# Normalising stage of a graph and expert layer: rows scaled on ScalarE, double buffers, the next group's sum ahead of this group's root

## The chip, the cores and the metric

The kernel runs on one core of a Trainium2 chip. The metric is the time on the device in microseconds (us), median over runs. The core has five engines that run their own instruction lists side by side: TensorE (PE; its weight loads are shown apart as PEld), VectorE (DVE), ScalarE (ACT), GpSimd (POOL) and SyncE (SP), which here issues the transfers. They wait for each other through semaphores only.

## The reference

3125 nodes with 256 features pass through a graph convolution with a mixture of 64 experts and batch norm, a linear-attention mixer, and then a dense layer of 8 experts. The stage that is changed is the batch norm of the first branch, the sum with the other branch, and the layer norm and gate logits that the dense layer begins with:

```python
    def _layernorm(x, axis=-1, eps=1e-05):
        m = jnp.mean(x, axis=axis, keepdims=True)
        v = jnp.var(x, axis=axis, keepdims=True)
        return (x - m) / jnp.sqrt(v + eps)
    ...
            mean = jnp.mean(y, axis=0)
            var = jnp.mean((y - mean) ** 2, axis=0)
            return (y - mean) * jax.lax.rsqrt(var + BN_EPS) * gamma + beta
    ...
        xf = x.reshape(-1, Dd)
        logits = xf @ gate_w + gate_b
    ...
    x = x + _L0_gnn_ref(xn, ...) + _L0_mix_ref(xn[None], ...)[0]
    x = x + _L0_ffn_ref(_layernorm(x, axis=-1)[None], ...)[0]
```

## The kernel before

The nodes are kept on chip as 25 tiles of 125 rows (`T`) by 256 features, in five groups (`NG`) of five tiles (`U`). `r.nodes` holds the graph branch, `r.acc` the input with the mixer's result (and beta). The program is a row of stages with a barrier between them: preparing, graph and mixer, routing and experts of the graph layer, its combination, `batch_norm`, then routing, experts and combination of the dense layer.

`batch_norm` is written by hand, one list for each engine; the order in the source is the order on the engine. First VectorE subtracts the column mean of all groups (L1703), ScalarE squares (L1758), TensorE sums the squares over the rows (L1775), and a factor `spread` for each column comes of it. Then come five groups, each of these steps:

- VectorE, `residual`: `nodes` times `spread` (L1715), added to `acc` (L1717), statistics of each of five tiles (L1721), aggregated to mean and variance (L1725).
- ScalarE: the square root of the five variances (L1763).
- VectorE, `normalised`: the reciprocal (L1734), and for each tile (x - mean) times the reciprocal root into `x` (L1739). There is one buffer `x`; the operation waits until the store of the previous group's is done.
- SyncE stores `x` to `p.tokens` (L1694), which the experts gather from later.
- TensorE transposes the five tiles, two halves each, into PSUM banks 0 to 2 (L1782), two tiles to a bank.
- ScalarE copies the transposed tiles to `xT` (L1766), once all five are turned.
- TensorE multiplies them with the gate weights of 8 columns into bank 3 (L1787).
- VectorE, `keep_logits`: adds the gate's bias and keeps the logits (L1729), for group g-1 between `residual(g)` and `normalised(g)`.

The groups are a loop of the hardware on each engine. The stage `prepare` does a similar layer norm, with the scaling on ScalarE (L391) behind a reciprocal (L307) and a shift (L308) on VectorE.

Of the kernel before, what the change touches and what calls it, by code (L numbers as in the profile page):

```python
# [6 lines left out]
ALU = mybir.AluOpType  # L7
ACT = mybir.ActivationFunctionType
# [1658 lines left out]

def batch_norm(nc, d, r, q, p):
    names = ("passed loaded centred squared squares_free squared_sum step roots"
             " product sum_ready sum_stats sum_moments sum_root sum_inverse x_ready x_stored xT_ready xT_kept logits_ready logits_kept")  # L1670
    with phase(nc, "norm", names) as k:
        s, sb = k.s, k.sb
        gamma, spread = sb("gamma", [T, D]), sb("spread", [T, D])
        gate_w, gate_b = sb("gate_w", [128, DC, E_FFN]), sb("gate_b", [T, E_FFN])
        squares = sb("squares", [T, U, D])
        stats, moments, root = sb("stats", [T, U, 6]), sb("moments", [T, U, 2]), sb("root", [T, U])
        x = sb("x", [T, U, D])
# [3 lines left out]
        logit_ps = k.banks[3][0:T, 0:U * E_FFN]  # L1681
        tile3 = lambda t, i: t[:, ds(i, 1), :].rearrange("p o d -> p (o d)")
        with nc.Block() as block:
            @block.sync
            def _(sp):
                for p0, p1 in ((0, SPLIT), (SPLIT, T)):
                    sp.dma_start(gamma[p0:p1], d["gnn_gamma"].partition_broadcast(p1 - p0)).then_inc(s["loaded"], 16)
                    sp.dma_start(gate_b[p0:p1], d["ffn_gate_b"].partition_broadcast(p1 - p0)).then_inc(s["loaded"], 16)
                sp.dma_start(gate_w[:], d["ffn_gate_w"].rearrange("(c p) n -> p c n", p=128)).then_inc(s["loaded"], 16)
                sp.sem_inc(s["x_stored"], 32)  # L1690
                with sp.Fori(0, NG) as g:
                    sp.wait_ge(s["x_ready"], U * g + U)
                    for p0, p1 in ((0, SPLIT), (SPLIT, T)):
                        sp.dma_start(rows_of(p.tokens, g)[p0:p1], x[p0:p1]).then_inc(s["x_stored"], 16)  # L1694
                sp.wait_ge(s["x_stored"], 32 * NG + 32)
                sp.wait_ge(s["loaded"], 80)

            @block.vector
            def _(dve):
                five = lambda x: x[:].unsqueeze(1).broadcast_to([T, U, D])  # L1700
                group = lambda x, g: x[:, ds(U * g, U), :]
                with dve.Fori(0, NG) as g:
                    nc.vector.tensor_tensor(group(r.nodes, g), group(r.nodes, g), five(q.mean), ALU.subtract).then_inc(s["centred"], 1)  # L1703
                dve.wait_ge(s["squared_sum"], 1)
                nc.vector.tensor_scalar(spread[:], sums, 1.0 / N, None, ALU.mult).then_inc(s["step"], 1)
                dve.wait_ge(s["roots"], 1)
                nc.vector.reciprocal(spread[:], spread[:]).then_inc(s["step"], 1)
                dve.wait_ge(s["step"], 2)
                dve.wait_ge(s["loaded"], 80)
                nc.vector.tensor_tensor(spread[:], spread[:], gamma[:], ALU.mult).then_inc(s["step"], 1)  # L1710
                dve.wait_ge(s["step"], 3)

                def residual(g):

                    nc.vector.tensor_tensor(group(r.nodes, g), group(r.nodes, g), five(spread), ALU.mult).then_inc(s["product"], 1)  # L1715
                    dve.wait_ge(s["product"], g + 1)
                    nc.vector.tensor_tensor(group(r.acc, g), group(r.acc, g), group(r.nodes, g), ALU.add).then_inc(s["sum_ready"], 1)  # L1717
                    dve.wait_ge(s["sum_ready"], g + 1)
                    dve.sem_inc(s["passed"], 1)
                    for u in range(U):  # L1720
                        nc.vector.bn_stats(stats[:, u, :], tile3(r.acc, U * g + u)).then_inc(s["sum_stats"], 1)  # L1721
                    dve.wait_ge(s["sum_stats"], U * g + U)
                    dve.sem_inc(s["passed"], 1)
                    for u in range(U):
                        nc.vector.bn_aggr(moments[:, u, :], stats[:, u, :]).then_inc(s["sum_moments"], 1)  # L1725

                def keep_logits(g):
                    dve.wait_ge(s["logits_ready"], U * g + U)
                    nc.vector.tensor_tensor(p.logits[:, ds(U * g, U), :], logit_ps.rearrange("p (u n) -> p u n", u=U),  # L1729
                                            gate_b[:].unsqueeze(1).broadcast_to([T, U, E_FFN]), ALU.add).then_inc(s["logits_kept"], 1)  # L1730
# [12 lines left out]
                residual(0)  # L1743
                normalised(0)
                with dve.Fori(1, NG) as g:
                    residual(g)
                    keep_logits(g - 1)
                    normalised(g)
                keep_logits(NG - 1)

            @block.scalar
            def _(act):
                with act.Fori(0, NG) as g:
                    for u in range(U):
# [6 lines left out]
                with act.Fori(0, NG) as g:  # L1761
                    act.wait_ge(s["sum_moments"], U * g + U)
                    nc.scalar.activation(root[:], moments[:, :, 1], ACT.Sqrt, bias=r.eps[0:T, :]).then_inc(s["sum_root"], 1)  # L1763
                    act.wait_ge(s["xT_ready"], U * g + U)
                    for u in range(U):
                        nc.scalar.activation(xT[:, u], turned[u].rearrange("p (c t) -> p c t", c=DC), ACT.Copy).then_inc(s["xT_kept"], 1)  # L1766

            @block.tensor
            def _(pe):
                pe.sem_inc(s["squares_free"], U)  # L1770
                nc.tensor.matmul(sums, r.zeros[0:T, 0:T], r.zeros[0:T, 0:D], start=True, stop=False)
                with pe.Fori(0, NG) as g:
                    for u in range(U):
                        pe.wait_ge(s["squared"], U * g + u + 1)
                        nc.tensor.matmul(sums, r.ones[:], squares[:, u, :], start=False, stop=False).then_inc(s["squares_free"], 1)  # L1775
                nc.tensor.matmul(sums, r.zeros[0:T, 0:T], r.zeros[0:T, 0:D], start=False, stop=True).then_inc(s["squared_sum"], 1)
                pe.wait_ge(s["loaded"], 80)
                with pe.Fori(0, NG) as g:
                    for u in range(U):
                        pe.wait_ge(s["x_ready"], U * g + u + 1)  # L1780
                        for c in range(DC):
                            done = nc.tensor.transpose(turned[u][:, c * T:(c + 1) * T], x[:, u, c * 128:(c + 1) * 128], r.ident[0:T, 0:T])  # L1782
                        done.then_inc(s["xT_ready"], 1)
                    for u in range(U):
                        pe.wait_ge(s["xT_kept"], U * g + u + 1)
                        for c in range(DC):
                            done = nc.tensor.matmul(logit_ps[:, u * E_FFN:(u + 1) * E_FFN], xT[:, u, c, :], gate_w[:, c, :], start=c == 0, stop=c == DC - 1)  # L1787
                        done.then_inc(s["logits_ready"], 1)


# [76 lines left out]
```

## Time and profile before

| | us |
|---|---|
| median of 3 runs | 1488.6 (1487.09 to 1494.95) |
| the profiled execution | 1485.03 |
| its span, first to last instruction | 1483.3 |
| TensorE busy in the span | 1209.7 (82%) |
| VectorE, ScalarE, GpSimd busy | 693.5, 332.1, 717.1 |
| mean granted TensorE clock | 0.869 of full |
| groups of the changed stage, 1130.4 to 1177.3 of the span | 46.9 |

Busy times are sums over the whole program; a stage can be bound by another engine than the whole. Times of starts are us from the span's start. Matmuls are pipelined and their ends are modelled.

### The profile page before, as it was taken

How to read it: one execution, taken by the hardware profiler on the slowest of the kernel's cores; microseconds unless marked ns; L12 is line 12 of the kernel's file. 1: busy time of each engine (PE TensorE's matmuls, PEld its weight loads, DVE VectorE, ACT ScalarE, POOL GpSimd, SP SyncE). 2: the span in 40 equal slices, each digit the busy share in tenths (PEclk: the TensorE clock that was granted, in tenths of full speed). 3: DMA queues.
4: the chain of work that ended last, by engine and by line, in shares of the span. 5: the costliest groups of instructions: out<-in, count | busy, mean ns of one | idle time of the engine just before them, and what ended most of it. 6: DMA issues, size and time to landing. Idle time of an engine off the chain costs nothing. (4 is left out here: it accounts for less than half of the span.)

```text
span 1483.3 us, 28233 instructions
## 1 busy us (share of the span) xinstructions
PE 1209.7 (82%) x7765; PEld 1025.4 (69%) x7765; DVE 693.5 (47%) x1882; ACT 332.1 (22%) x966; POOL 717.1 (48%) x703
## 2 busy tenths in 40 slices
PE   3936996898989898973599999999486639999937
PEld 3624684687778687861499899988455529999934
DVE  5652575334241414168233323333376664656527
ACT  1620110111111111141223322332104113333310
POOL 1057577777777777500255555555200015666520
PEclk9967896898999998995699999999786559999965
DMA  6075234333333333230587898877421115232346
GB/s 133 2 251 166 73 87 153 104 96 98 102 104 105 101 104 103 72 88 0 165 252 251 269 321 254 275 259 241 116 79 36 53 61 156 71 96 71 125 107 180
DMA packets 125538, 199.43 MB, mean 134 GB/s; under 512 B 18640, under 2 KB 79978, under 8 KB 125471
## 3 DMA queue, kind: packets, MB, share of 16 engines
q1 hardware_dynamic: 88291, 108.65, 23.6%
q0 software_dynamic: 32400, 83.51, 19.2%
q10 hardware_dynamic: 4780, 6.43, 1.7%
q8 instruction: 35, 0.57, 0.2%
q14 instruction: 32, 0.26, 0.1%
HBM read 166.51 MB, written 37.03 MB: 137 GB/s over the span
## 5 line engine op out<-in xcount | busy, mean ns | idle before, releaser
L630 POOL DMA_INDIRECT graph_rows<-scaled_nodes,src_idx x391 | 399.5, 1022 | 139.6 <-issue 117.9
L997 PE MATMUL graph_psum<-graph_hot,graph_rows 128*128 128x128 f32 x1568 | 204.3, 294 | 13.1 <-DVE graph_hot L719 9.3
L997 PEld LDWEIGHTS graph_psum<-graph_hot,graph_rows 128*128 128x128 f32 x1568 | 199.9, 209 | 20.7 <-DVE graph_hot L719 11.7
L1539 PE MATMUL graph_experts_psum<-graph_experts_xT,graph_experts_w1s 128*128 128x128 f32 x1360 | 167.7, 277 | 4.4 <-DMA graph_experts_w1s<-in_gnn_w 4.4
L1539 PEld LDWEIGHTS graph_experts_psum<-graph_experts_xT,graph_experts_w1s 128*128 128x128 f32 x1360 | 159.8, 193 | 6.0 <-DVE graph_experts_xT L1457 5.3
L1549 PE MATMUL graph_experts_psum<-graph_experts_w2s,graph_experts_hidden 128*128 128x256 f32 x672 | 159.0, 380 | 0.7 <-ACT graph_experts_hidden L1507 0.7
L1431 POOL DMA_INDIRECT graph_pairs<-graph_experts_y,graph_experts_y_idx x84 | 86.4, 1029 | 124.8 <-DVE graph_experts_x_idx L1461 88.2
L1507 ACT ACTIVATE graph_experts_hidden<-graph_experts_psum,graph_experts_b1T 128x128 f32<-128x128 f32 x340 | 96.9, 368 | 222.1 <-PE graph_experts_psum L1539 221.7
L733 DVE TENSOR_SCALAR graph_base_bc<-graph_base_bc 128x1 f32<-128x1 f32 x49 | 7.5, 154 | 270.2 <-PE graph_psum L997 261.5
L1549 PEld LDWEIGHTS graph_experts_psum<-graph_experts_w2s,graph_experts_hidden 128*128 128x128 f32 x672 | 121.4, 191 | 13.8 <-issue 0.8
L1423 POOL DMA_INDIRECT graph_experts_x<-graph_tokens,graph_experts_x_idx x90 | 90.8, 1009 | 82.6 <-DVE graph_experts_x_idx L1461 56.4
L1071 PE MATMUL graph_psum<-graph_h2T,graph_w 128*128 128x512 f32 (+1 forms) x320 | 97.8, 463 | 18.3 <-ACT graph_h2T L934 18.3
L1539 PE MATMUL dense_experts_psum<-dense_experts_xT,dense_experts_w1s 128*128 128x128 f32 x848 | 104.6, 277 | 0.0
L1539 PEld LDWEIGHTS dense_experts_psum<-dense_experts_xT,dense_experts_w1s 128*128 128x128 f32 x848 | 100.0, 194 | 0.2 <-issue 0.2
L1549 PE MATMUL dense_experts_psum<-dense_experts_w2s,dense_experts_hidden 128*128 128x256 f32 x416 | 98.5, 380 | 0.7 <-ACT dense_experts_hidden L1507 0.7
L1071 PEld LDWEIGHTS graph_psum<-graph_h2T,graph_w 128*128 128x128 f32 x320 | 53.7, 205 | 61.7 <-issue 42.2
L1423 POOL DMA_INDIRECT dense_experts_x<-dense_tokens,dense_experts_x_idx x58 | 66.7, 1150 | 55.0 <-DVE dense_experts_x_idx L1461 38.3
L1079 PE MATMUL graph_psum<-graph_w,xnT 128*125 128x256 f32 x400 | 89.3, 381 | 4.4 <-ACT xnT L939 4.4
L1507 ACT ACTIVATE dense_experts_hidden<-dense_experts_psum,dense_experts_b1T 128x128 f32<-128x128 f32 x212 | 60.5, 368 | 132.7 <-PE dense_experts_psum L1539 132.3
L1431 POOL DMA_INDIRECT dense_pairs<-dense_experts_y,dense_experts_y_idx x52 | 54.9, 1056 | 64.6 <-DVE dense_experts_x_idx L1461 46.2
L1079 PEld LDWEIGHTS graph_psum<-graph_w,xnT 128*125 128x125 f32 x400 | 73.9, 188 | 15.6 <-ACT xnT L939 5.2
L1549 PEld LDWEIGHTS dense_experts_psum<-dense_experts_w2s,dense_experts_hidden 128*128 128x128 f32 x416 | 75.1, 191 | 8.8 <-issue 0.8
(453 smaller groups left out, 1572.3 us busy)
## 6 DMA issues: line engine op xcount, KB each, us to landing
graph_experts_w1s<-in_gnn_w SPq DMA_DIRECT2D x64, 512.0 KB
graph_experts_w2s<-in_gnn_w SPq DMA_DIRECT2D x64, 512.0 KB
graph_rows<-scaled_nodes,src_idx POOLq DMA_INDIRECT x391
graph_pairs<-graph_blank SPq DMA_DIRECT2D x1, 5600.0 KB
dense_experts_w1s<-in_ffn_W SPq DMA_DIRECT2D x8, 512.0 KB
dense_experts_w2s<-in_ffn_W SPq DMA_DIRECT2D x8, 512.0 KB
graph_combine_y<-graph_pairs SPq DMA_DIRECT2D x13, 224.0 KB
dense_combine_y<-dense_pairs SPq DMA_DIRECT2D x13, 224.0 KB
```

Of the source, the lines that this page charges most:

```text
L630: nc.gpsimd.indirect_dma_start(out=rows[:, GC * n + c, :], out_offset=None, in_=a.h_dram[:, :], in_offset=bass.IndirectOffsetOnAxis(ap=a.s ...
L733: nc.vector.tensor_scalar(base_bc[:, g:g + 1], base_bc[:, g:g + 1], float(W), None, ALU.add).then_inc(s["moved"], 1)
L997: done = nc.tensor.matmul(seg[:, c * W:(c + 1) * W], rows[:, GC * (g % RING) + e, c * 128:(c + 1) * 128], hot[:, e, :], start=e == 0, stop ...
L1071: done = nc.tensor.matmul(wide[m % 2][:, lo:hi], w1[:, c, m * 128:(m + 1) * 128], h2T[:, c, lo:hi], start=c == 0, stop=c == DC - 1)
L1079: done = nc.tensor.matmul(slot[u][0:T, :], hidden[:, m, u * T:(u + 1) * T], w2[:, m, :], start=m == 0, stop=m == FC - 1)
L1423: nc.gpsimd.indirect_dma_start(out=x[:, w, :], out_offset=None, in_=q.tokens[:, :], in_offset=bass.IndirectOffsetOnAxis(ap=x_idx[:, w:w + ...
L1431: nc.gpsimd.indirect_dma_start(out=q.pairs[:, :], in_=y[:, v, w, :], in_offset=None, bounds_check=2 * N - 1, oob_is_err=False, out_offset= ...
L1507: done = nc.scalar.activation(hidden[:, v, j, :], up_ps[v][:, j * W * B:(j + 1) * W * B], ACT.Gelu, bias=b1T[:, j, ds(e, 1)])
L1539: done = nc.tensor.matmul(up_ps[v][:, j * W * B:(j + 1) * W * B], w1s[:, n, c, j * 128:(j + 1) * 128], xT[:, v, c, :], start=c == 0, stop= ...
L1549: done = nc.tensor.matmul(down_ps[v][:, w * D:(w + 1) * D], hidden[:, v, j, w * B:(w + 1) * B], w2s[:, n, j, :], start=j == 0, stop=j == H ...
```

## The change

The scaling moves from VectorE to ScalarE, as x times `root` plus `shift`, where `shift` is minus the mean times the reciprocal root, computed by a new small operation of VectorE. `x`, `moments`, `root`, `shift` and the PSUM of the logits exist twice, and groups alternate between the two; the stores of the two `x` count on a semaphore each. On VectorE `residual(g + 1)` now stands ahead of `inverse_of(g)`, the moments of g + 1 behind it. On ScalarE the root of group g + 1 stands between the scaling and the copies of group g, and each copy waits for its own PSUM bank only. The loops over groups are written out.

```diff
             @block.vector
...
-                def normalised(g):
-                    dve.wait_ge(s["sum_root"], g + 1)
-                    nc.vector.reciprocal(root[:], root[:]).then_inc(s["sum_inverse"], 1)
-                    dve.wait_ge(s["sum_inverse"], g + 1)
-                    dve.wait_ge(s["x_stored"], 32 * g + 32)
-                    for u in range(U):
-                        i = U * g + u
-                        nc.vector.tensor_scalar(x[:, u, :], tile3(r.acc, i), moments[:, u, 0:1], root[:, u:u + 1],
-                                                ALU.subtract, ALU.mult).then_inc(s["x_ready"], 1)
+                def inverse_of(g):
+                    v = g % 2
+                    dve.wait_ge(s["sum_root"], g + 1)
+                    nc.vector.reciprocal(root[v][:], root[v][:]).then_inc(s["sum_inverse"], 1)
+                    dve.wait_ge(s["sum_inverse"], g + 1)
+                    nc.vector.scalar_tensor_tensor(shift[v][:], moments[v][:, :, 0], -1.0, root[v][:], ALU.mult, ALU.mult).then_inc(s["sum_shifted"], 1)
...
-                residual(0)
-                normalised(0)
-                with dve.Fori(1, NG) as g:
-                    residual(g)
-                    keep_logits(g - 1)
-                    normalised(g)
+                residual(0)
+                moments_of(0)
+                for g in range(NG):
+                    if g + 1 < NG:
+                        residual(g + 1)
+                    inverse_of(g)
+                    if g + 1 < NG:
+                        moments_of(g + 1)
+                    if g > 0:
+                        keep_logits(g - 1)
                 keep_logits(NG - 1)
 
             @block.scalar
...
+                def normalise(g):
+                    v = g % 2
+                    act.wait_ge(s["sum_shifted"], g + 1)
+                    if g > 1:
+                        act.wait_ge(s[f"x_stored{v}"], 32 * (g // 2))
+                        act.wait_ge(s["xT_ready"], U * (g - 1))
+                    for u in range(U):
+                        nc.scalar.activation(x[v][:, u, :], r.acc[:, U * g + u, :], ACT.Identity, scale=root[v][:, u:u + 1],
+                                             bias=shift[v][:, u:u + 1]).then_inc(s["x_ready"], 1)
+
+                def keep_turned(g):
+                    for u in range(U):
+                        act.wait_ge(s["xT_ready"], U * g + (U if u == U - 1 else (u | 1) + 1))
                         nc.scalar.activation(xT[:, u], turned[u].rearrange("p (c t) -> p c t", c=DC), ACT.Copy).then_inc(s["xT_kept"], 1)
+                root_of(0)
+                for g in range(NG):
+                    normalise(g)
+                    if g + 1 < NG:
+                        root_of(g + 1)
+                    keep_turned(g)
 
             @block.tensor
...
                         done.then_inc(s["xT_ready"], 1)
+                    if g > 1:
+                        pe.wait_ge(s["logits_kept"], g - 1)
```

On VectorE, from the first group on, the instructions stood so before (the rows below follow the factor for each column, `norm_spread`; `norm_x` is the scaled tile):

```order
L1715 TENSOR_TENSOR nodes<-nodes,norm_spread 125x1280
L1717 TENSOR_TENSOR acc<-acc,nodes 125x1280
L1721 BN_STATS norm_stats<-acc 125x6 x5
L1725 BN_AGGR norm_moments<-norm_stats 125x2 x5
L1734 RECIPROCAL norm_root<-norm_root 125x5
L1739 TENSOR_SCALAR norm_x<-acc,norm_moments,norm_root 125x256 x5
```

and now, for the first group and into the second:

```order
L1716 TENSOR_TENSOR nodes<-nodes,norm_spread 125x1280
L1718 TENSOR_TENSOR acc<-acc,nodes 125x1280
L1723 BN_STATS norm_stats<-acc 125x6 x5
L1726 BN_AGGR norm_moments<-norm_stats 125x2 x5
L1716 TENSOR_TENSOR nodes<-nodes,norm_spread 125x1280
L1718 TENSOR_TENSOR acc<-acc,nodes 125x1280
L1732 RECIPROCAL norm_root<-norm_root 125x5
L1734 SCALAR_TENSOR_TENSOR norm_shift<-norm_moments,norm_root 125x5
L1723 BN_STATS norm_stats<-acc 125x6 x5
L1726 BN_AGGR norm_moments<-norm_stats 125x2 x5
```

The second group's two sums have moved ahead of the first group's reciprocal, the shift is new, and the scaling is gone from the engine.

On ScalarE a group had a root and five copies of turned tiles, in a loop; the list of the changed kernel, from the table load ahead of the groups to the copies of group 1, is:

```order
L1762 ACT_TABLE_LOAD
L1762 ACTIVATE norm_spread<-norm_spread,eps 125x256
L1765 ACTIVATE norm_root<-norm_moments,eps 125x5
L1774 ACTIVATE norm_x<-acc,norm_shift,norm_root 125x256 x5
L1765 ACTIVATE norm_root<-norm_moments,eps 125x5
L1780 ACTIVATE norm_xT<-norm_psum 128x250 x5
L1774 ACTIVATE norm_x<-acc,norm_shift,norm_root 125x256 x5
L1765 ACTIVATE norm_root<-norm_moments,eps 125x5
L1780 ACTIVATE norm_xT<-norm_psum 128x250 x5
```

The five scalings of each group stand in front of the next group's root, and that in front of this group's copies; there is no second table load in the stage.

## Rows read from the trace of the kernel before

**Rows 1.** The page: the span, and busy us of each engine.
```profile
span 1483.3 us, 28233 instructions
PE 1209.7 (82%) x7765; PEld 1025.4 (69%) x7765; DVE 693.5 (47%) x1882; ACT 332.1 (22%) x966; POOL 717.1 (48%) x703
```

**Rows 2.** Stretches: length, busy us of PE, PEld, DVE, ACT, POOL; clock, DMA, GB/s.
```profile
1146.35:1154.60 8.25, 6.72 (x32) 6.21 (x31) 7.08 (x21) 1.76 (x6) 0.00 (x0) 0.50 0.27 78
...
1130.40:1177.40 47.00, 33.56 (x150) 30.98 (x150) 35.54 (x95) 8.82 (x30) 0.00 (x0) 0.50 0.23 68
```

**Rows 3.** Waits in 1130.4 to 1177.4: us in total, times, longest.
```profile
PE norm_psum L1782 <- DVE norm_x L1739: 14.1, 5, 9.8
```

**Rows 4.** Timeline of the first group: start us, us, instruction, idle before.
```profile
1130.40 1.49 DVE L1715 TENSOR_TENSOR nodes<-nodes,norm_spread 125x1280 f32<-125x1280 f32 x1
...
1133.57 1.73 DVE L1721 BATCH_NORM_STATS2 norm_stats<-acc 125x6 f32<-125x256 f32 x5
1135.45 0.45 DVE L1725 BATCH_NORM_AGGREGATE norm_moments<-norm_stats 125x2 f32<-125x6 f32 x5 [0.15 <-DVE norm_stats L1721]
1135.93 0.30 ACT L1763 ACTIVATE norm_root<-norm_moments,eps 125x5 f32<-125x5 f32 x1 [7.81 <-DVE norm_moments L1725]
...
1136.49 1.70 DVE L1739 TENSOR_SCALAR norm_x<-acc,norm_moments,norm_root 125x256 f32<-125x256 f32 x5
...
1138.11 1.48 DVE L1715 TENSOR_TENSOR nodes<-nodes,norm_spread 125x1280 f32 x1
...
1139.35 1.47 ACT L1766 ACTIVATE norm_xT<-norm_psum 128x250 f32<-128x250 f32 x5 [3.11 <-PE norm_psum L1782]
...
1139.78 4.37 PE L1787 MATMUL norm_psum<-norm_gate_w,norm_xT 128*125 128x8 f32 x20 [0.47 <-ACT norm_xT L1766]
```

**Rows 5.** Timeline of a steady group.
```profile
1145.20 2.34 PE L1782 MATMUL norm_psum<-ident,norm_x 125*128 125x125 f32 x10 [1.06 <-DVE norm_x L1739]
...
1153.45 2.34 PE L1782 MATMUL norm_psum<-ident,norm_x 125*128 125x125 f32 x10 [1.06 <-DVE norm_x L1739]
```

**Rows 6.** Timeline of the stage's end and the next stage's start.
```profile
1172.74 4.37 PE L1787 MATMUL norm_psum<-norm_gate_w,norm_xT 128*125 128x8 f32 x20 [0.47 <-ACT norm_xT L1766]
1177.14 0.20 DVE L1729 TENSOR_TENSOR dense_logits<-norm_psum,norm_gate_b 125x40 f32<-125x40 f32 x1 [5.98 <-PE norm_psum L1787]
...
1178.11 0.36 DVE L1204 TENSOR_REDUCE dense_route_big<-dense_logits 125x25 f32<-125x200 f32 x1 [0.77 <-PEq L85]
```

**Rows 7.** Preparing stage: timeline, and its table load by line.
```profile
65.73 1.28 PE L452 MATMUL prepare_psum<-ident,nodes 125*128 125x125 f32 x10
...
68.16 0.19 DVE L307 RECIPROCAL prepare_rstd<-prepare_root 125x5 f32<-125x5 f32 x1 [0.44 <-ACT prepare_root L385]
68.38 0.17 DVE L308 SCALAR_TENSOR_TENSOR prepare_shift<-prepare_moments,prepare_rstd 125x5 f32<-125x5 f32 x1
...
68.58 2.57 ACT L391 ACTIVATE nodes<-acc,prepare_shift,prepare_rstd 125x256 f32<-125x256 f32 x5 [0.53 <-DVE prepare_shift L308]
...
69.23 2.40 PE L452 MATMUL prepare_psum<-ident,nodes 125*128 125x125 f32 x10 [0.30 <-ACT nodes L391]
...
L385 ACT ACT_TABLE_LOAD x1 | 1.3, 1283 | 18.2 <-DVE prepare_moments L301 18.2
```

**Rows 8.** Stretches: the squares' start and end, and the last combining stage.
```profile
1113.00:1118.00 5.00, 4.87 (x12) 3.86 (x13) 5.00 (x4) 3.09 (x10) 0.00 (x0) 0.50 0.07 12
1119.00:1127.00 8.00, 8.00 (x39) 6.76 (x37) 0.00 (x0) 7.19 (x16) 0.00 (x0) 1.00 0.00 0
...
1444.90:1474.40 29.50, 27.67 (x70) 17.46 (x70) 24.35 (x48) 4.41 (x25) 0.00 (x0) 0.50 0.75 207
```

**Rows 9.** SyncE's waits in 1130 to 1180.
```profile
SPq L1683 <- DMA dense_tokens<-norm_x: 2.8, 1, 2.8
```

**Rows 10.** The page: an instruction queue's packets, MB, share of 16 engines.
```profile
q8 instruction: 35, 0.57, 0.2%
```

More of the change, by code:

```diff
@@ L1669, in batch_norm @@
     names = ("passed loaded centred squared squares_free squared_sum step roots"
[L1670 removed]
+             " product sum_ready sum_stats sum_moments sum_root sum_inverse sum_shifted x_ready x_stored0 x_stored1 xT_ready xT_kept logits_ready logits_kept")
     with phase(nc, "norm", names) as k:
@@ L1675, in batch_norm @@
         squares = sb("squares", [T, U, D])
-        stats, moments, root = sb("stats", [T, U, 6]), sb("moments", [T, U, 2]), sb("root", [T, U])
-        x = sb("x", [T, U, D])
+        stats = sb("stats", [T, U, 6])
+        moments, root, shift = ([sb(f"{n}{v}", [T, U] + more) for v in range(2)] for n, more in (("moments", [2]), ("root", []), ("shift", [])))
+        x = [sb(f"x{v}", [T, U, D]) for v in range(2)]
         xT = sb("xT", [128, U, DC, T])
@@ L1680, in batch_norm @@
         turned = [k.banks[u // 2][:, (u % 2) * 256:(u % 2) * 256 + DC * T] for u in range(U)]
-        logit_ps = k.banks[3][0:T, 0:U * E_FFN]
+        logit_ps = [k.banks[3 + v][0:T, 0:U * E_FFN] for v in range(2)]
         tile3 = lambda t, i: t[:, ds(i, 1), :].rearrange("p o d -> p (o d)")
@@ L1689, in _ @@
                 sp.dma_start(gate_w[:], d["ffn_gate_w"].rearrange("(c p) n -> p c n", p=128)).then_inc(s["loaded"], 16)
-                sp.sem_inc(s["x_stored"], 32)
-                with sp.Fori(0, NG) as g:
+                for g in range(NG):
                     sp.wait_ge(s["x_ready"], U * g + U)
                     for p0, p1 in ((0, SPLIT), (SPLIT, T)):
-                        sp.dma_start(rows_of(p.tokens, g)[p0:p1], x[p0:p1]).then_inc(s["x_stored"], 16)
-                sp.wait_ge(s["x_stored"], 32 * NG + 32)
+                        sp.dma_start(rows_of(p.tokens, g)[p0:p1], x[g % 2][p0:p1]).then_inc(s[f"x_stored{g % 2}"], 16)
+                for v in range(2):
+                    sp.wait_ge(s[f"x_stored{v}"], 32 * ((NG + 1 - v) // 2))
                 sp.wait_ge(s["loaded"], 80)
@@ L1724, in residual @@
                     for u in range(U):
-                        nc.vector.bn_aggr(moments[:, u, :], stats[:, u, :]).then_inc(s["sum_moments"], 1)
+                        nc.vector.bn_aggr(moments[g % 2][:, u, :], stats[:, u, :]).then_inc(s["sum_moments"], 1)
+                    dve.wait_ge(s["sum_moments"], U * g + U)
+                def inverse_of(g):
[4 more added lines that the diff above has]
+                    nc.vector.scalar_tensor_tensor(shift[v][:], moments[v][:, :, 0], -1.0, root[v][:], ALU.mult, ALU.mult).then_inc(s["sum_shifted"], 1)
@@ L1760, in _, with root_of @@
                 nc.scalar.activation(spread[:], spread[:], ACT.Sqrt, bias=r.eps[0:T, :]).then_inc(s["roots"], 1)
-                with act.Fori(0, NG) as g:
+                def root_of(g):
                     act.wait_ge(s["sum_moments"], U * g + U)
-                    nc.scalar.activation(root[:], moments[:, :, 1], ACT.Sqrt, bias=r.eps[0:T, :]).then_inc(s["sum_root"], 1)
-                    act.wait_ge(s["xT_ready"], U * g + U)
-                    for u in range(U):
-                        nc.scalar.activation(xT[:, u], turned[u].rearrange("p (c t) -> p c t", c=DC), ACT.Copy).then_inc(s["xT_kept"], 1)
+                    nc.scalar.activation(root[g % 2][:], moments[g % 2][:, :, 1], ACT.Sqrt, bias=r.eps[0:T, :]).then_inc(s["sum_root"], 1)
+                def normalise(g):
[4 more added lines that the diff above has]
+                        act.wait_ge(s["xT_ready"], U * (g - 1))
+                    for u in range(U):
+                        nc.scalar.activation(x[v][:, u, :], r.acc[:, U * g + u, :], ACT.Identity, scale=root[v][:, u:u + 1],
[3 more added lines that the diff above has]
+                        act.wait_ge(s["xT_ready"], U * g + (U if u == U - 1 else (u | 1) + 1))
+                        nc.scalar.activation(xT[:, u], turned[u].rearrange("p (c t) -> p c t", c=DC), ACT.Copy).then_inc(s["xT_kept"], 1)
+                root_of(0)
+                for g in range(NG):
+                    normalise(g)
+                    if g + 1 < NG:
+                        root_of(g + 1)
+                    keep_turned(g)
             @block.tensor
@@ L1777, in _ @@
                 pe.wait_ge(s["loaded"], 80)
-                with pe.Fori(0, NG) as g:
+                for g in range(NG):
                     for u in range(U):
@@ L1781, in _ @@
                         for c in range(DC):
-                            done = nc.tensor.transpose(turned[u][:, c * T:(c + 1) * T], x[:, u, c * 128:(c + 1) * 128], r.ident[0:T, 0:T])
+                            done = nc.tensor.transpose(turned[u][:, c * T:(c + 1) * T], x[g % 2][:, u, c * 128:(c + 1) * 128], r.ident[0:T, 0:T])
                         done.then_inc(s["xT_ready"], 1)
+                    if g > 1:
+                        pe.wait_ge(s["logits_kept"], g - 1)
                     for u in range(U):
@@ L1786, in _ @@
                         for c in range(DC):
-                            done = nc.tensor.matmul(logit_ps[:, u * E_FFN:(u + 1) * E_FFN], xT[:, u, c, :], gate_w[:, c, :], start=c == 0, stop=c == DC - 1)
+                            done = nc.tensor.matmul(logit_ps[g % 2][:, u * E_FFN:(u + 1) * E_FFN], xT[:, u, c, :], gate_w[:, c, :], start=c == 0, stop=c == DC - 1)
                         done.then_inc(s["logits_ready"], 1)
```

7 lines of the change are left out of this document (3 added, 4 removed).

## The prediction

> **What bounds the kernel now.** I read the page first, then the waits, the timeline and the table by stretches of the normalising stage. The page says that TensorE is busy for 1209.7 of 1483.3 us [rows 1], but this is an average over stages, and the change touches one of 47 us. In that stage TensorE is busy for 33.56 us and VectorE for 35.54, and over one steady group VectorE has 7.08 of 8.25 us, TensorE 6.72, ScalarE 1.76 [rows 2]. The waits say who waits last: TensorE waited 14.1 us for the normalised rows of VectorE [rows 3]. VectorE's remaining time in a group is gaps of waits on its own results, and one round trip of 0.5 us to ScalarE for the root. So VectorE sets the pace of this stage, with a period of 8.24 us, the distance between the transposes of two groups (1145.20 to 1153.45) [rows 5]. Whatever ends this stage sooner ends the kernel sooner, as the next stage's first reduction starts 0.77 us after the last logits are kept, behind a barrier [rows 6].
>
> **What is moved, and the cost of each.** I write R, M, I, N, T and K for: residual (two operations over 1280 columns), moments (five statistics, five aggregations), inverse and shift, normalise, copy of the turned rows, keeping of the logits.
>
> VectorE loses N: five operations from 1136.49 to 1138.11, where the next R begins, so 1.62 us a group [rows 4]. It gains a shift of 125x5, which in the preparing stage takes 0.17 us, 0.22 behind its reciprocal; so I is 0.4 us [rows 7]. R is 3.17 us (1130.40 to 1133.57), M is 1133.57 to about 1135.90, with the new wait on the aggregates 2.4 [rows 4], K is 0.2 [rows 6]. The sum is 3.17 + 2.4 + 0.4 + 0.2 = 6.2 us a group. The wait for the root disappears, since the next R (3.17 us) lies over it.
>
> ScalarE gains N. The same operation on the same shape, rows of 125x256 with a scale and a shift for each partition, is in the preparing stage: five of them take 2.57 us, and TensorE's transposes start 0.65 us behind the first and are then fed in 2.40 us [rows 7]. VectorE's five took 1.70, so the operation itself is dearer on ScalarE. T is 1.47 [rows 4], the root 0.30 [rows 4], the sum 2.57 + 1.47 + 0.30 = 4.3 us a group. Sqrt, Copy and this operation alternate in the preparing stage behind one table load [rows 7], and the order of the changed kernel has none beyond the one already there, so I take no switch of tables.
>
> TensorE does the same work: transposes 2.35 us (2.34 in a steady group), logits 4.37 [rows 5, 6], 6.72 together. With VectorE at 6.2 and ScalarE at 4.3 it becomes the bound. Today it also idles 1.06 us for x and 0.47 for T in a group. The second wait exists because T begins only after all five tiles are turned; now T begins after two, and T's first copy is done before the fifth transpose. I keep 0.08 us a group for what is left of both: the period is 6.80, bounds 6.72 (no gap) and 7.19 (the gap of 0.47 kept).
>
> Is x there in time? By this working N(1) starts at 1145.6, its first tile reaches TensorE at 1146.2, and the logits of group 0 end at 1147.2: one microsecond in hand, the smallest of the four. Root(g+1) stands ahead of T(g) on ScalarE and needs M(g+1). For group 1 it is done at 1148.4, and T is needed at 1149.6, when five tiles are turned. K(g) stands between M and R on VectorE and waits for logits; in the last two rounds it holds VectorE for a few tenths, and I(4) still ends near 1161.5 while TensorE needs x(4) at 1167.6. The waits for the other x buffer's store are covered: a store's wait ends about 2.8 us after its issue [rows 9], and x(2) begins some 9 us after x(0) is out. Without this cover each group would pay those 2.8 us.
>
> The start is paid for. R(1) now stands ahead of I(0), and nothing else can run meanwhile: 1130.40 + 3.17 + 2.38 + 3.17 + 0.4 = 1139.5 for the shift. N(0) starts at 1139.55; M(1) ends at 1141.9, but root(1) waits behind N(0) (2.57) until 1142.1 and T(0) behind root(1) until 1142.4. The logits of group 0 then start 0.43 later (as from 1139.35 to 1139.78 before) [rows 4], at 1142.85. Before they started at 1139.78: 3.07 us later. Four periods follow, of 6.80 where they were 8.24: 4 x 1.44 = 5.76 earlier. The tail behind the last logits is unchanged. The net is 5.76 - 3.07 = **2.7 us earlier**. The two bounds of the period give 3.0 and 1.1 earlier. SyncE's stores come a few microseconds earlier and end before the last logits, as now. The two more semaphores to clear, and the loop branches taken out, I cost at nothing: the stage's end has 0.77 us from the last logits to the next stage, of which they can change a part.
>
> The profiled execution took 1485.03 us, so it would take 1482.3. The median of the runs is 1488.6, 3.6 above that execution; the forecast for the median is 1488.6 - 2.7 = 1485.9.
>
> **Rivals.**
> *No gain (chance 0.15).* The gaps stay: x arrives just in time with its 0.65 us and T with its 0.47. Then the period is 6.72 + 1.12 = 7.84, four periods give 1.6, the start costs 3.07, and the stage is 1.5 us longer: 1490.1. For it speaks that three engines now pass work in a ring of fixed order; against it the hand of one microsecond above.
>
> *TensorE's clock rises (0.10).* In the whole stage the granted clock is 0.50, the level of 1.2 GHz, with TensorE 71% busy [rows 2]. In the squares just ahead it was 0.50 in the first 5 us, with TensorE busy for 4.87 of them, and then 1.00 (2.4 GHz) [rows 8]. Now the stage would have hardly a gap from 1142.85 on. At the higher level ten transposes take 1.28 us instead of 2.35 [rows 7]; the logits would take between 4.37 and half of it. Either way TensorE needs at most 5.65 us, and VectorE's 6.2 becomes the bound: M(4) would end at 1141.9 + 3 x 5.97 + 0.4 = 1160.2, root and I at 1161.0, T(3) to 1162.5, N(4) and its transposes to 1165.1, logits with their copy 2.6 more, K at 1168.0. That is 9.3 us earlier, 1479.3, and less if the clock rises late. Against it: in the last stage TensorE was busy for 27.67 of 29.50 us and stayed at 0.50 [rows 8]. The Trainium skill (TensorE: Matmul & The Clock Gate, the part on the clock gate) has the clock go to full rate once the engine is kept busy, and by that the rival would be the forecast; the same page's part on PE-mode transposes says that transposes do not count as busy in the same way, by which it would fall. The trace holds one case each way; I lean on the longer one, and on this stage's own transposes, which make a third of its TensorE time.
>
> *Slower: code loading (0.05).* Five groups now stand as straight code in place of a loop on each of four engines, and the instruction queue must bring it. Its 35 packets took 0.2% of 16 engines' span, 1.4 us each [rows 10]; a round trip on a queue is nearer to 2.8 [rows 9]. One such stall of 2.7 us on the path cancels the gain, and that is the point from which this rival decides. Stalls on ScalarE, TensorE and VectorE in turn would be 8.4 us, net 5.7 slower, 1494.3. Against it, the stage before is already straight code and shows no such idle time.
>
> **How the numbers follow.** The forecast has 0.70. About 0.5% (7.4 us) is what a measurement of this kernel can tell from no change: its three runs lie 7.9 us apart. The forecast and the rival without a gain lie inside; the clock rival outside for nine tenths of its chance, and 0.04 for spread makes faster 0.13. Slower is 0.05: part of the code rival and spread. The range goes from the clock rival (1479.3) to just over the rival without a gain, 1479.5 to 1490.5. It leaves out the rest.
>
> **What would show it.** In the changed profile, logits start at 1142.9 if the squares end as before, and their starts lie 6.8 us apart (step of the period); five N take 2.57 us on ScalarE; the shift of group 0 lands 3.6 us behind the root (step of the start); TensorE has no wait for x after group 0; clock 0.50 throughout; last logits kept 44.2 us after the first R starts, where it is 46.9 now. The prediction is wrong if N takes long enough (over 3.5 us) to feed TensorE late, if VectorE's round exceeds 6.8, if the clock rises, or if engines stand idle with nothing to wait for.

## The result, and the profile after

| | before | changed |
|---|---|---|
| median, us | 1487.21 (8 runs) | 1478.70 (8 runs) |
| ratio, 95% interval | | 0.9936 [0.9911, 0.9961] |
| profiled execution, its span, us | 1485.03, 1483.3 | 1477.63, 1475.9 |
| stage, first residual to last kept logits, us | 46.94 | 41.18 |
| period of a group (transposes to transposes), us | 8.24 | 6.18 |
| first logits behind the first residual, us | 9.38 | 11.87 |

The changed kernel was 8.5 us faster by the medians, where 2.7 was forecast. 1478.7 lies just under the range given (1479.5 to 1490.5). In the profiles the stage itself is 5.76 us shorter.

The page of the changed kernel shows the work moved: VectorE has 6 us less than in [rows 1], ScalarE 13 us more, TensorE the same.

```profile
span 1475.9 us, 28097 instructions
PE 1208.2 (82%) x7765; PEld 1025.4 (69%) x7765; DVE 687.6 (47%) x1862; ACT 345.1 (23%) x991; POOL 713.2 (48%) x703
```

By stretches, columns as in [rows 2]: first the whole stage, then one steady period.

```profile
1127.68:1168.86 41.18, 31.42 (x150) 30.44 (x150) 28.02 (x75) 21.37 (x55) 0.00 (x0) 0.52 0.27 78
1149.93:1156.11 6.18, 6.18 (x31) 6.18 (x32) 5.53 (x15) 4.50 (x12) 0.00 (x0) 0.50 0.35 104
```

In the steady period TensorE is busy for all of 6.18 us, VectorE for 5.53. TensorE is the bound now. The waits of the stage (us in total, times, longest) agree:

```profile
PE norm_psum L1802 <- ACT norm_x L1774: 12.8, 1, 12.8
DVE dense_logits L1738 <- PE norm_psum L1809: 12.4, 4, 6.0
```

TensorE waited for scaled rows once, before group 0; in [rows 3] it had done so five times. VectorE waits for TensorE's logits four times; the two long waits, 5.5 and 6.0 us, come at the end, when it has nothing else to do. The timeline of the start answers to [rows 4] (start us, us, instruction, idle before):

```profile
1127.68 1.49 DVE L1716 TENSOR_TENSOR nodes<-nodes,norm_spread 125x1280 f32<-125x1280 f32 x1
...
1132.98 0.30 ACT L1765 ACTIVATE norm_root<-norm_moments,eps 125x5 f32<-125x5 f32 x1 [7.58 <-DVE norm_moments L1726]
1132.98 1.49 DVE L1716 TENSOR_TENSOR nodes<-nodes,norm_spread 125x1280 f32<-125x1280 f32 x1
...
1136.26 0.17 DVE L1734 SCALAR_TENSOR_TENSOR norm_shift<-norm_moments,norm_root 125x5 f32<-125x5 f32 x1
...
1136.46 2.57 ACT L1774 ACTIVATE norm_x<-acc,norm_shift,norm_root 125x256 f32<-125x256 f32 x5 [3.17 <-DVE norm_shift L1734]
...
1137.20 2.56 PE L1802 MATMUL norm_psum<-ident,norm_x 125*128 125x125 f32 x10 [12.80 <-ACT norm_x L1774]
...
1139.55 4.35 PE L1809 MATMUL norm_psum<-norm_gate_w,norm_xT 128*125 128x8 f32 x20
```

The root is done at 1133.28, and its shift comes 3.15 us later, because the residual of group 1 stands in between. The steady part and the end answer to [rows 5, 6]:

```profile
1149.93 2.33 PE L1802 MATMUL norm_psum<-ident,norm_x 125*128 125x125 f32 x10
...
1152.05 4.21 PE L1809 MATMUL norm_psum<-norm_gate_w,norm_xT 128*125 128x8 f32 x20
...
1156.11 2.33 PE L1802 MATMUL norm_psum<-ident,norm_x 125*128 125x125 f32 x10
...
1164.41 4.21 PE L1809 MATMUL norm_psum<-norm_gate_w,norm_xT 128*125 128x8 f32 x20
1168.66 0.20 DVE L1738 TENSOR_TENSOR dense_logits<-norm_psum,norm_gate_b 125x40 f32<-125x40 f32 x1 [5.98 <-PE norm_psum L1809]
```

Here is the error of the sum. The ten transposes last 2.33 us, but the logits begin 2.12 us after the first of them, and the next transposes 4.06 us after the first of the logits (4.21 long). The last matmul of a group still runs for about 0.2 us when the next group's first has started. Back to back the pitches (the distances from start to start) count, 2.12 + 4.06 = 6.18, not the lengths.

The profile after starts its first residual 2.72 us earlier than the one before (1127.68 against 1130.40), behind code that is the same in both. By size this matches what the medians show beyond the stage, and the runs below look at it.

### The profile page after: what moved, and what is told of

Same layout as the page of the kernel before. It is cut to its first block and busy times, and to the rows that moved or that the text cites. A ratio compares the mean times of both kernels' runs of the same rounds, so it can differ in the third digit from the quotient of the medians.

```text
span 1475.9 us, 28097 instructions
## 1 busy us (share of the span) xinstructions
PE 1208.2 (82%) x7765; PEld 1025.4 (69%) x7765; DVE 687.6 (47%) x1862; ACT 345.1 (23%) x991; POOL 713.2 (48%) x703
```

## The experiments

The stage's length is taken from each profile, from the start of the first residual to the end of the last kept logits. It repeats: 41.2 us in three profiles of the changed kernel, 46.94 in both of the kernel before. In the table a period is the distance between the first transposes of two groups; behind its first group the changed kernel has one of 6.55 (6.32 from logits to logits), then 6.18.

| kernel | stage, us | period, us | median, us (runs) | ratio to before |
|---|---|---|---|---|
| before, again (b_again) | 46.9 | 8.24 | 1485.6 (1) | |
| loops written out (e1_unroll) | 46.1 | 8.02 | 1486.28 (12) | 0.9993 [0.9979, 1.0007] |
| and scaling on ScalarE (e2_scale) | 49.6 | 8.71 | 1490.8 (1) | |
| changed, scaling on VectorE (e7_vector) | 45.5 | 7.1 to 8.1 | 1487.9 (1) | |
| changed, one x (e6_onex) | 43.4 | 6.6 to 7.2 | 1487.4 (1) | |
| changed, one bank (e5_onebank) | 41.2 | 6.18 | 1484.1 (1) | |
| changed (a_again) | 41.2 | 6.18 | 1478.57 (8) | 0.9959 [0.994, 0.9977] |
| changed (a_third) | 41.2 | 6.18 | 1482.17 (12) | 0.9969 [0.9956, 0.9982] |
| changed, no sum ahead (e4_inorder) | 38.4 | 6.18 | 1478.31 (6) | 0.9937 [0.9917, 0.9958] |
| the same (e4_again) | 38.4 | 6.18 | 1478.72 (8) | 0.9947 [0.993, 0.9965] |
| changed, half the gate (e3_half) | 35.5 | 5.5 to 5.7, last 4.6 | 1487.8 (1) | |

**Loops written out.** Before, with

```diff
-                with dve.Fori(1, NG) as g:
+                for g in range(1, NG):
```

and so for the other three engines.

> The kernel before with its four loops over the five groups written out, nothing else. The stage length is taken from the start of the first residual to the end of the last kept logits: 46.94 us before, 41.18 changed. Theory A (the prediction's, that loops cost nothing): 46.9, whole kernel as before. Theory B: the registers and branches of the loops sit between VectorE's instructions; its first group, which stood outside the loop, took 7.71 us without keeping logits, the looped ones 8.24. Written out, the period is about 7.7 and the stage 44.7 us, the kernel 2 us faster. Outside the stage nothing should move; if the changed kernel's other 2.7 us come of straight code, they show here too.

The period fell from 8.24 to 8.02 us and the stage to 46.1, 0.8 us less. So the loops do cost something in the stage (theory A falls), but a third of what theory B had. What B left out is that a written-out group still has its wait for the last logits: they are kept at 1148.77 to 1148.97, and the inverse and the scaling (1149.10) start right behind. In the time of the whole kernel the interval takes in no change.

**The scaling alone on ScalarE.** One more edit to that kernel, with all buffers single and the old order:

```diff
-                        nc.vector.tensor_scalar(x[:, u, :], tile3(r.acc, i), moments[:, u, 0:1], root[:, u:u + 1],
-                                                ALU.subtract, ALU.mult).then_inc(s["x_ready"], 1)
+                    nc.vector.scalar_tensor_tensor(shift[:], moments[:, :, 0], -1.0, root[:], ALU.mult, ALU.mult).then_inc(s["sum_shifted"], 1)
...
+                        nc.scalar.activation(x[:, u, :], r.acc[:, U * g + u, :], ACT.Identity, scale=root[:, u:u + 1],
+                                             bias=shift[:, u:u + 1]).then_inc(s["x_ready"], 1)
```

> The kernel before, loops written out, and the scaling moved to ScalarE with the shift; still one buffer of each, the old order on VectorE, one bank of logits. Theory A (the move of work is the gain): VectorE needs about 6.1 us a group, TensorE about 6.8 with the gap ahead of the logits, stage about 41 us. Theory B (the order is the gain): keeping the logits of the last group stands ahead of this group's inverse on VectorE and now waits for TensorE: scaling to logits 7.7 us, then the inverse 0.4, so the period stays near 8.1 and the stage near 46 us.

The stage became longer, 49.6 us, 3.5 more than in the kernel with only its loops written out. Its timeline, one group:

```profile
1143.52 4.37 PE L1792 MATMUL norm_psum<-norm_gate_w,norm_xT 128*125 128x8 f32 x20 [0.47 <-ACT norm_xT L1771]
...
1145.27 0.30 ACT L1763 ACTIVATE norm_root<-norm_moments,eps 125x5 f32<-125x5 f32 x1 [0.71 <-DVE norm_moments L1726]
1147.93 0.20 DVE L1730 TENSOR_TENSOR dense_logits<-norm_psum,norm_gate_b 125x40 f32<-125x40 f32 x1 [2.69 <-PE norm_psum L1792]
...
1148.26 0.17 DVE L1739 SCALAR_TENSOR_TENSOR norm_shift<-norm_moments,norm_root 125x5 f32<-125x5 f32 x1
...
1149.11 2.65 PE L1787 MATMUL norm_psum<-ident,norm_x 125*128 125x125 f32 x10 [1.22 <-ACT norm_x L1767]
```

The root is ready at 1145.57, but VectorE stands 2.69 us at the last group's logits, which are queued ahead of the inverse. The three engines work in a ring, scaling to transposes to copies to logits to inverse, of 8.71 us. It is theory B's mechanism; its size was 0.6 us a group too small, for it fed the transposes faster than ScalarE does. The ring is older than this edit: it was there before, and the wait for the logits with it (see the next section). The move lengthened it.

**The scaling back on VectorE, all else as changed.**

```diff
-                    nc.vector.scalar_tensor_tensor(shift[v][:], moments[v][:, :, 0], -1.0, root[v][:], ALU.mult, ALU.mult).then_inc(s["sum_shifted"], 1)
+                    for u in range(U):
+                        nc.vector.tensor_scalar(x[v][:, u, :], r.acc[:, U * g + u, :], moments[v][:, u, 0:1], root[v][:, u:u + 1],
+                                                ALU.subtract, ALU.mult).then_inc(s["x_ready"], 1)
```

> The changed kernel with the scaling left on VectorE, right behind the inverse, all else as changed (double buffers, the sum ahead, two banks, copies by bank). Theory A (the work taken off VectorE is needed): its round is 7.3 us, longer than TensorE's 6.18, and the stage takes about 43.6 us. Theory B (the order and the buffers are the gain, ScalarE does not matter): 41.2 us, or less, since VectorE's scaling feeds TensorE sooner.

45.5 us: theory A, with a round of VectorE of 7.14 to 7.25 us (residual to residual). It is 1.9 us above what A worked out. A left out that ScalarE's root of the next group waits for VectorE's moments and holds the copies behind it; so the first logits start at 1147.48 and not at 1145.7. Neither half is the gain by itself. Against the kernel with only its loops written out (46.1 us), the new order with the scaling on VectorE gives 0.6 us, the scaling on ScalarE in the old order loses 3.5, and both together give 4.9. Against the kernel before these are 1.4, -2.6 and 5.8.

One part of the new order no run takes back: that a copy waits only for its own bank. Before, the logits started 2.82 us behind the first transposes (1145.20 to 1148.02), now 2.12; an estimate from these two is 0.7 us a group.

**One bank of logits.**

```diff
-                    if g > 1:
-                        pe.wait_ge(s["logits_kept"], g - 1)
+                    if g > 0:
+                        pe.wait_ge(s["logits_kept"], g)
```

> The changed kernel with the logits of all groups in one bank of PSUM, so that TensorE waits for the last group's logits to be kept before it writes the next. Theory A: they are kept 0.4 us after the next transposes begin, long before the logits are due, so the stage stays at 41.2 us. Theory B (the second bank is part of the gain): TensorE waits in each group, 42.4 us or more.

41.2 us, as theory A says. The second bank is worth nothing here.

**One buffer x.**

```diff
-        x = [sb(f"x{v}", [T, U, D]) for v in range(2)]
+        x = [sb("x", [T, U, D])] * 2
...
-                    if g > 1:
-                        act.wait_ge(s[f"x_stored{v}"], 32 * (g // 2))
-                        act.wait_ge(s["xT_ready"], U * (g - 1))
+                    if g > 0:
+                        act.wait_ge(s[f"x_stored{1 - v}"], 32 * ((g + 1) // 2))
+                        act.wait_ge(s["xT_ready"], U * g)
```

> The changed kernel with one buffer of scaled rows: the scaling waits for the last group's transposes and store. Theory A: the store is done about 3.4 us after the last scaled tile, which delays the scaling by 0.5 to 1 us but leaves TensorE fed; stage 41.2 to 42.5 us. Theory B (the second buffer carries the gain, as the prediction priced its cover at 2.8 us a group): about 50 us.

43.4 us, above theory A's bound and far under theory B's. Scalings start 6.6 to 7.2 us apart, which is their 2.57 us and 4.0 to 4.6 more. The profile names no releaser for this wait; the last transposes and copies and the shift were done well before (the second scaling starts at 1151.22, the shift was ready at 1150.15 and the last copy at 1148.65), so what is left is the store. It takes longer than A's 3.4, the copies queued behind the scaling come late, and the logits with them. The second buffer is worth 2.2 us, about 0.55 a group, not the 2.8 a group that the prediction named as the price without cover: most of a store still lies over other work of the group.

**Half of the gate's matmuls left out.**

```diff
-                        for c in range(DC):
+                        for c in range(1):
```

> The changed kernel with half of the gate's matmuls left out (only the first 128 features go into the logits). Theory A (TensorE sets the period of 6.18 us in the changed kernel): TensorE then needs 4.2 us a group, VectorE's 5.8 becomes the bound, the stage takes about 35.6 us. Theory B (another engine or the ring of waits sets it): the stage is shorter only by the last group's logits, 39 us.

35.5 us: theory A. TensorE's waits for scaled rows come back (about 1.0 us a group), and the period is VectorE's:

```profile
PE norm_psum L1802 <- ACT norm_x L1774: 15.7, 4, 12.8
```

So TensorE is what sets 6.18, and VectorE's round of 5.7 stands 0.5 us behind it. The median of this kernel says nothing: other logits send other rows to the experts, and its last experts' stage took some 10 us longer.

**The sum ahead taken back.** All else as changed:

```diff
-                    if g + 1 < NG:
-                        residual(g + 1)
-                    inverse_of(g)
-                    if g + 1 < NG:
-                        moments_of(g + 1)
-                    if g > 0:
-                        keep_logits(g - 1)
-                keep_logits(NG - 1)
+                inverse_of(0)
+                for g in range(1, NG):
+                    residual(g)
+                    moments_of(g)
+                    if g > 1:
+                        keep_logits(g - 2)
+                    inverse_of(g)
+                keep_logits(NG - 2)
+                keep_logits(NG - 1)
...
-                    if g + 1 < NG:
-                        root_of(g + 1)
                     keep_turned(g)
+                    if g + 1 < NG:
+                        root_of(g + 1)
```

> The changed kernel with the next group's sum no longer ahead of this group's root: VectorE does residual, moments, (logits of two groups back), inverse for each group in turn, ScalarE scales, copies, and then takes the next root. Theory A (TensorE is the bound once it has started, so only the start counts): its first transposes start 3.1 us sooner, its first logits 2.5 us sooner, the period stays 6.18, stage 38.7 us, kernel 2.5 us faster than the changed one. Theory B (the sum ahead is needed to hide the root): VectorE waits for the root each group, the period rises to 6.6 or more, stage 40.4 us or more.

38.4 us. Theory A had 38.7:

```profile
1136.12 1.49 DVE L1716 TENSOR_TENSOR nodes<-nodes,norm_spread 125x1280 f32<-125x1280 f32 x1
...
1142.04 0.17 DVE L1734 SCALAR_TENSOR_TENSOR norm_shift<-norm_moments,norm_root 125x5 f32<-125x5 f32 x1
...
1147.82 0.19 DVE L1732 RECIPROCAL norm_root<-norm_root 125x5 f32<-125x5 f32 x1 [0.43 <-ACT norm_root L1765]
...
1149.40 2.33 PE L1802 MATMUL norm_psum<-ident,norm_x 125*128 125x125 f32 x10
...
1155.58 2.33 PE L1802 MATMUL norm_psum<-ident,norm_x 125*128 125x125 f32 x10
```

VectorE waits 0.43 us for the root in the first two groups; from group 2 on, kept logits lie in that place and no wait is left. The period stays at TensorE's 6.18. The first shift is ready 6.1 us behind the first residual instead of 8.75. The sum ahead of the root hides a wait that no longer bounds anything, and pays for it at the start. The hand is small: VectorE's round is 5.93 to 6.0 us here, 0.2 under TensorE's.

**How the rest of the program falls.** The changed kernel and this one were measured again, and the kernel before was profiled again.

> The changed kernel once more, unedited. It was 8.5 us faster by the medians while its stage is 5.8 us shorter. Theory A (the stage is all; the rest is how the stage of the first experts falls out in one execution or another): over more runs the gain comes down to about 5.8 us, ratio 0.996, and the profile's stage takes 41.2 us again while its start, after unchanged code, lies anywhere in the 9 us that the profiles show so far. Theory B (about 2.7 us more are gained elsewhere for good): ratio 0.994 or below again and a stage start near 1127.7 us.

> The changed kernel a third time, on the same chip and beside the same runs of before as the kernel without the sum ahead, to tell those two apart. Stage 41.2 us; ratio to before 0.996 if the stage is all that counts.

> The kernel without the sum ahead, again. Theory A (a stage that is 2.8 us shorter ends the program 2.8 us sooner): ratio to before 0.994, median 2 to 4 us under the changed kernel's in this job. Theory B (the rest of the program gives it back): the two medians within 1 us over this many runs.

> The kernel before, unedited, for a second profile. Its stage takes 46.9 us again; its first experts' stage, which is the same code in all kernels here and has taken from 341.9 to 347.3 us, takes another value within some microseconds of these. If it takes 344.0 us to a tenth as in the first profile, the spread comes from the kernels and not from the executions.

The changed kernel came to ratios of 0.9936, 0.9959 and 0.9969. Over the three, its 28 runs have a mean of 1480.2 us, and the 56 runs of before beside all kernels 1487.0: 6.8 us, with about 0.7 for the error of the difference. The stage's 5.76 lies within twice that; the first ratio was the largest of the three gains. The kernel without the sum ahead has a mean of 1479.0 over 14 runs, 8.0 under before, where its stage is 8.6 shorter. Beside the changed kernel on the same chip its median was 3.5 us lower, its mean 2.5 with about 0.9 for the error; its stage says 2.8, and that is theory A. But the two intervals of this job overlap, and over all runs of both kernels the means are only 1.2 apart, with 0.8 for the error. So the 2.8 us are shown in the stage; in the whole time they are likely, not shown.

The spread is in code that no kernel here changes. The first experts' stage, from its first matmul to the combining stage's first operation, took 340.9 to 348.7 us over all thirteen profiles, in the two of the kernel before 344.0 and 345.2, in the two without the sum ahead 347.3 and 346.3; so two executions of one kernel differ here too. But the three profiles of the changed kernel took 341.9, 342.3 and 340.9 there and start the changed stage at 1127.7 to 1128.0, where the two of before start it at 1130.4 and 1130.7. These three took 1477.5 to 1478.0 in all, while the 28 runs go from 1474.6 to 1483.8 with a mean of 1480.2, so they stand for the faster part. Straight code alone does not bring it: the kernel with its loops written out has a median 0.8 us under before, as much as its stage. Behind the stage nothing is gained either, for from the last kept logits to the end of the span the three take 306.8 to 307.0 us and the two of before 306.0 and 306.1. Whether about 1 us of the 6.8 is gained ahead of the stage for good stays open.

## Why the prediction was wrong

The forecast was 2.7 us. The stage gave 5.76, and the medians 8.5, of which the part beyond the stage is not explained by any term of the sum and came down to about 1 us, with 0.7 for the error, over more runs.

- **What bounds the stage now**: right. With the scaling gone from VectorE, TensorE does.
- **What bound it before**: misread, though the sum did not use it, as the old period was measured. The prediction gave VectorE the pace, and its gaps to "waits on its own results, and one round trip of 0.5 us to ScalarE for the root". The waits in the stage before, and one round of it, say otherwise:

```profile
DVE dense_logits L1729 <- PE norm_psum L1787: 8.4, 5, 6.0
DVE norm_root L1734 <- ACT norm_root L1763: 0.4, 1, 0.4
...
1144.73 1.70 DVE L1739 TENSOR_SCALAR norm_x<-acc,norm_moments,norm_root 125x256 f32 x5
...
1147.58 1.47 ACT L1766 ACTIVATE norm_xT<-norm_psum 128x250 f32<-128x250 f32 x5 [3.56 <-PE norm_psum L1782]
...
1148.02 4.37 PE L1787 MATMUL norm_psum<-norm_gate_w,norm_xT 128*125 128x8 f32 x20 [0.47 <-ACT norm_xT L1766]
...
1152.54 0.20 DVE L1729 TENSOR_TENSOR dense_logits<-norm_psum,norm_gate_b 125x40 f32 x1 [0.61 <-PE norm_psum L1787]
...
1152.98 1.70 DVE L1739 TENSOR_SCALAR norm_x<-acc,norm_moments,norm_root 125x256 f32 x5
```

  VectorE waited for the root in group 0 only; in each later group it waited 0.61 us for TensorE's logits. Scaling, transposes (1145.20), copies, logits, keeping, inverse and scaling again close a ring of 8.25 us, each step right behind the one before it. It bound the stage, and VectorE's own path was shorter: the root was ready at 1152.26, 0.4 us before the inverse started. In the changed order, which waits neither for the last logits nor for the root there, the same work with the scaling on VectorE has a round of 7.14 to 7.25 us. So the new order opened the ring, and the move shortened VectorE's round; this is why each alone gave little or lost.
- **The step that failed: the new period.** "The period is 6.80, bounds 6.72 (no gap) and 7.19" is a sum of lengths, 2.35 + 4.37. Each holds a tail of about 0.2 us that the next group's start overlaps, and 0.08 was added for gaps that there are none of. Measured 6.18, outside the bounds. From first logits to last, four periods, it was 27.2 forecast and 24.86 measured (6.32 and three of 6.18): 2.3 of the 3.1 us that the stage's forecast missed. The trace before had most of it. These are its two groups of matmuls (busy us, mean ns of one | idle before):

```profile
L1787 PE MATMUL norm_psum<-norm_gate_w,norm_xT 128*125 128x8 f32 x100 | 21.8, 357 | 2.3 <-ACT norm_xT L1766 2.3
L1782 PE MATMUL norm_psum<-ident,norm_x 125*128 125x125 f32 x50 | 11.7, 421 | 14.1 <-DVE norm_x L1739 14.1
```

  Twenty of 0.36 us take 4.37, so they start (4.37 - 0.36) / 19 = 0.211 apart, 4.22 for twenty; the ten transposes of 0.42 in 2.34 give 2.13. The sum would have been 6.35. The other 0.17 is that logits last 4.35 to 4.37 us where TensorE waits for the copies and 4.21 where it does not, which only the profile after shows.
- **The start**: sized at 3.07 us, measured 2.49, 0.6 of the 3.1. The residual was priced at 3.17 from [rows 4] and takes 3.06 now, the first moments 2.24, not 2.38. The change also removed two increments of a semaphore (`passed`) between VectorE's operations, which the prediction overlooked; the kernel with only its loops written out keeps them, and has 3.16 and 2.37. That they are the cause is likely, as the traces show no other operation between, but no run removes them alone. With two residuals and one moments on this path they are 0.4 of the 0.6; the rest is that the first copies start 2.66 us behind the first scaling, not 2.85.
- **The tail behind the last logits**, put as unchanged, is 4.45 us instead of 4.60 from their start, as they last 4.21: the last 0.15.
- **Loops at nothing**: not so in the old order, where they cost 0.8 us of the stage. In the changed one VectorE's round is 5.7 us and TensorE's 6.18, so a loop's 0.2 us a group would hardly show; this is an estimate from those runs.
- **The order on each engine**: the hand of one microsecond for x was there. TensorE waited for x only ahead of group 0. Five scalings took 2.57 us, as in [rows 7], with no further table load.
- **Rival, no gain**: did not come. **Rival, code loading**: no stall shows; the stage's idle time is accounted for by waits.
- **Rival, the clock rises**: its time (1479.3) is the nearest to the median, but its mechanism did not happen. The clock stayed at 0.50 while TensorE was busy without a gap. Three stretches, columns as in [rows 2]:

```profile
1138.00:1148.00 10.00, 10.00 (x49) 9.34 (x48) 9.66 (x27) 7.11 (x21) 0.00 (x0) 0.50 0.44 127
1148.00:1158.00 10.00, 10.00 (x49) 10.00 (x50) 7.89 (x28) 7.50 (x19) 0.00 (x0) 0.50 0.30 88
1158.00:1168.00 10.00, 10.00 (x51) 10.00 (x50) 0.20 (x1) 4.92 (x13) 0.00 (x0) 0.50 0.37 107
```

  The Trainium skill (TensorE: Matmul & The Clock Gate, the part on the clock gate) would have it rise; the trace does not agree. Whether the transposes or the gate's matmuls of 8 columns kept it low, no run here tells apart.
- **The range**: it stood on the period's bounds and on the clock. The same sum with the 6.35 that the pitches of before give is 4 x 1.89 - 3.07 = 4.5 us, 1484.1; with all terms as measured it is 5.8, 1482.8. Both lie inside the range. The first median fell below it because the part beyond the stage came on top, and medians of one kernel were 1478.6 to 1482.2 here, so the range should have been some 4 us wider on each side.

## What to carry to other kernels

When a stage's bound moves to an engine that will then run without gaps, take its period from pitches (start to start, or the length less one instruction's over the count less one), since the lengths of groups that stood apart count their tails. Before that, follow one round of the old period from an operation to itself through every engine: where each step starts right behind the last, it is this ring that sets the period, and not the engine with the most work. Moving work is then worth only as much as the order lets through: here the move alone cost 3.5 us of the stage, because VectorE's wait for TensorE's logits stood ahead of the inverse, and ScalarE is the slower of the two at this step of the ring. And once the bound has moved, look again at what was hidden for its sake: undoing the sum ahead gave 2.8 us of the stage.

## What the runs showed of the hardware

- TensorE was busy for 30.0 of 30.0 us by the profile's spans (1138 to 1168, changed kernel), with transposes and the gate's matmuls of 8 columns, and its granted clock stayed at 0.50, 1.2 GHz. In the squares of the kernel before it had risen to 1.00 [rows 8].
- Back to back at that clock, groups of 10 transposes of 125x128 and of 20 of the gate's matmuls follow each other after 2.12 and 4.06 us, while they last 2.33 and 4.21.
- ScalarE's operation with a scale and a shift for each partition lasts 0.59 us for 125x256, and five of them take 2.57, so they follow each other every (2.57 - 0.59) / 4 = 0.50; Square, without them, lasts 0.42. By line, changed kernel (busy us, mean ns of one | idle before):

```profile
L1774 ACT ACTIVATE norm_x<-acc,norm_shift,norm_root 125x256 f32<-125x256 f32 x25 | 12.8, 591 | 6.8 <-DVE norm_shift L1734 6.8
L1760 ACT ACTIVATE norm_squares<-nodes 125x256 f32 x25 | 9.9, 415 | 14.5 <-DVE nodes L1704 12.4 <-PE norm_psum L1795 1.8
```

  The Trainium skill (ScalarE: Activation LUTs, What ACT_TABLE_LOAD costs) says that each operand held per partition adds about 93 ns and that neighbours overlap by as much; its 186 + 0.833 x 256 + 2 x 93 = 585 ns (an estimate from that page) agrees with the trace's 591 (589 in the preparing stage of the kernel before).
